# Edge loop of a graph attention layer: half-block row sums and weighing, bias and maxima as matmuls, late sums in the next turn

### Which function is being tuned?

```python
Q, K, V = h @ Wq, h @ Wk, h @ Wv                 # (6250, 8, 32) each, f32
score = einsum('ehd,ehd->eh', K[src], Q[dst]) / sqrt(32) + edge_bias
m = segment_max(score, dst)                      # per destination node
ex = exp(score - m[dst])
denom = segment_sum(ex, dst)
out = segment_sum((ex / denom[dst])[:, :, None] * V[src], dst)   # then @ Wp + bp
# then residual, layer norm, FFN with gelu, residual, layer norm, and a last layer norm
```

### Which lines change?

- The scale 1/sqrt(32) is put into the Q parts in the first stage. The table of biases is stored untransposed, with steps as rows, and is loaded as 8 rows of 128 for a block.
- VectorE's head sums take 4 steps in one instruction instead of 2, and its weighing as well. The instructions that add the bias and subtract the maxima are gone.
- TensorE adds the bias to the transposed scores (a matmul with a 0/1 matrix, `spread`), and makes score + bias - maximum by three matmuls into one PSUM region, which ScalarE's exponential reads directly.
- The gathers of a block are released in two halves of 4 steps, each by the weighing of that half.
- The two late steps of a block (6 and 7) are added and put back at the start of the next turn. TensorE reads the tile numbers of a block in three loads instead of five.
- The order of each engine's work within a turn is changed accordingly, and the first three turns are peeled off the loop.

The core of the diff; lines left out are marked by a line of dots. The first `slot` is that of TensorE, the second that of ScalarE; the orders after `weigh` are those of VectorE.

```diff
-                nc.scalar.activation(q_parts[:, 2 * p:2 * p + 2, 0:DIM], q_two[(KV_TILES + p) % 5], ACT.Copy).then_inc(q_hi, 1)
+                nc.scalar.activation(q_parts[:, 2 * p:2 * p + 2, 0:DIM], q_two[(KV_TILES + p) % 5], ACT.Copy,
+                                     scale=SCALE).then_inc(q_hi, 1)
...
-                V.tensor_tensor(q_rest[p % 3][:], q_two[(KV_TILES + p) % 5], q_parts[:, 2 * p:2 * p + 2, 0:DIM],
-                                ALU.subtract).then_inc(q_rest_ready, 1)
+                V.scalar_tensor_tensor(q_rest[p % 3][:], q_two[(KV_TILES + p) % 5], SCALE, q_parts[:, 2 * p:2 * p + 2, 0:DIM],
+                                       ALU.mult, ALU.subtract).then_inc(q_rest_ready, 1)
...
+        def slots(eng, slot):
+
+            for b in range(PEEL):
+                slot(b, b // RING, b % RING, b == 0, True, True)
+            with eng.Fori(0, TURNS) as k:
+                for q in range(RING):
+                    slot(RING * k + PEEL + q, k + PEEL // RING, q, False, True, True)
+            for b in range(TAIL, BLOCKS):
+                slot(b, b // RING, b % RING, False, b + 1 < BLOCKS, b + 2 < BLOCKS)
...
-                pool.wait_ge(kv_free, b + 1)
-                pool.sem_inc(pool_go, 1)
+                for h in range(2):
+                    pool.wait_ge(x_ready, 2 * b + h + 1)
+                    pool.sem_inc(pool_go, 1)
+                    for j in range(HALF * h, HALF * h + HALF):
+                        nc.gpsimd.indirect_dma_start(
+                            out=kv[:, q * BLK + j, :], out_offset=None, in_=dram["kv"],
+                            in_offset=bass.IndirectOffsetOnAxis(ap=idx[:, q, j:j + 1], axis=0)).then_inc(gathered[q], 16)
+            slots(pool, gather)
...
+            def load_late(b, q):
+                sp.dma_start(late[:, q, :], dram["tile"][:, bass.ds(b * BLK + BY_PE, BLK - BY_PE)]).then_inc(late_in[q], 16)
+
             def load_bias(b, q):
-                sp.dma_start(bias[:, q, :], dram["bias_t"][:, bass.ds(b * BLK, BLK)]).then_inc(bias_in[q], 16)
+                sp.dma_start(bias[q], dram["bias_r"][bass.ds(b * BLK, BLK), :]).then_inc(bias_in[q], 16)
...
-            def turn_score(b, q):
-                pe.wait_ge(score_ready, b + 1)
+            def turn_score(b, turn, q):
+
+                pe.wait_ge(bias_in[q], 16 * turn + 16)
                 pe.sem_inc(pe_go, 1)
-                nc.tensor.transpose(score_t, score[:, q, :], ident[:]).then_inc(score_turned, 1)
+                pe.wait_ge(reduced, 2 * b + 2)
+                nc.tensor.matmul(score_t, score[:], ident[:], start=True, stop=False)
+                nc.tensor.matmul(score_t, spread, bias[q], start=False, stop=True).then_inc(score_turned, 1)
...
-            def turn_max(b):
+            def differences(b, q):
+
+                if not (isinstance(b, int) and b == 0):
+
+                    pe.wait_ge(prob_ready, b)
 
                 pe.wait_ge(max_ready, b + 1)
-                pe.sem_inc(pe_go, 1)
-                nc.tensor.transpose(max_e, seg_max, ident[0:L, 0:L]).then_inc(max_turned, 1)
-
+                nc.tensor.matmul(diff, ident[:], score[:], start=True, stop=False)
+                nc.tensor.matmul(diff, bias[q], spread, start=False, stop=False)
+                nc.tensor.matmul(diff, seg_max, minus, start=False, stop=True).then_inc(diff_ready, 1)
...
+                    pe.wait_ge(x_ready, 2 * b + h + 1 + 6)
+                for j in (j0, j0 + 1):
...
-                nc.tensor.matmul(o_ps[j % 4][:, 0:XC], keep_t[:], t_acc[:, bass.ds(tile[j - BY_PE], 1), :],
-                                 start=False, stop=True).then_inc(summed, 1)
-
+                nc.tensor.matmul(o_ps[j % 4][:, 0:XC], ident[0:NT, :], t_acc[0:NT, bass.ds(tile[j - BY_PE], 1), :],
+                                 start=False, stop=True).then_inc(added, 1)
...
+            def slot(b, turn, q, first, more, more2):
...
+                if not first:
+                    old = regs(late[0:1, q0, :], late_in[q0], t0)
+                    add_sums(b - 1, old, 6)
+                if more:
+                    pick_q(b + 1, q1, 3, regs(tiles[0:1, q1, 6:8], tiles_in[q1], t1))
+                if more2:
+                    hot_rows(t2, q2, 0, n)
+                if not first:
+                    add_sums(b - 1, old, 7)
+                if more2:
+                    ahead = regs(tiles[0:1, q2, 0:6], tiles_in[q2], t2)
                 sums(b, 0, more)
+                if more2:
+                    pick_q(b + 2, q2, 0, ahead[0:2])
+                sums(b, 2, more)
                 if more:
-                    pick_q(b + 1, q1, 3, load_tiles(t1, q1, 3))
-                sums(b, 2, more)
+                    hot_mod(t1, q1, 0, n + (1 if more2 else 0))
                 if more2:
-                    pick_q(b + 2, q2, 0, load_tiles(t2, q2, 0))
+                    pick_q(b + 2, q2, 1, ahead[2:4])
+                if more:
+                    turn_score(b + 1, t1, q1)
                 sums(b, 4, more)
-                if more:
-                    hot_mod(t1, q1, 0, n + (1 if more3 else 0))
-                    turn_score(b + 1, q1)
                 if more2:
-                    pick_q(b + 2, q2, 1, load_tiles(t2, q2, 1))
-                if more3:
-                    hot_rows(b + 3, turn + 1, q, 0, n + 2)
+                    hot_rows(t2, q2, 1, n + 2)
                 sums(b, 6, more)
                 if more:
-                    turn_max(b + 1)
-                    hot_mod(t1, q1, 1, n + (3 if more3 else 1))
-                add_sums(b, tile0, 6)
+                    differences(b + 1, q1)
+                    hot_mod(t1, q1, 1, n + (3 if more2 else 1))
                 if more2:
-                    pick_q(b + 2, q2, 2, load_tiles(t2, q2, 2))
-                add_sums(b, tile0, 7)
+                    pick_q(b + 2, q2, 2, ahead[4:6])
...
+            def slot(b, turn, q, first, more, more2):
...
+                if not first:
+                    old = regs(q0, t0)
+                    put_sums(b - 1, 6, old)
+                if more2:
+                    hot_rows(q2, 0, n)
+                if not first:
+                    copy_cut(b - 1, 6)
+                    put_sums(b - 1, 7, old)
+                    copy_cut(b - 1, 7)
+                if more:
+                    hot_mod(0, n + (1 if more2 else 0))
                 copy_cut(b, 0)
                 copy_cut(b, 1)
                 copy_cut(b, 2)
+                if more2:
+                    hot_rows(q2, 1, n + 2)
+                copy_cut(b, 3)
                 if more:
-                    hot_mod(0, n + (1 if more3 else 0))
-                copy_cut(b, 3)
-                if more3:
-                    hot_rows(q, 0, n + 2)
+                    exponential(b + 1)
+                    hot_mod(1, n + (3 if more2 else 1))
+                    keep_max(b + 1)
                 copy_cut(b, 4)
                 copy_cut(b, 5)
-                if more:
-                    exponential(b + 1)
-                    keep_max(b + 1)
-                put_sums(b, 6, tile)
-                if more:
-                    hot_mod(1, n + (3 if more3 else 1))
-                copy_cut(b, 6)
-                put_sums(b, 7, tile)
-                copy_cut(b, 7)
-
...
+            def multiply(b, turn, q, pair):
+
+                if pair == 0:
+                    dve.wait_ge(gathered[q], BLK * 16 * turn + BLK * 16)
+                if pair % 2 == 0 and not (isinstance(b, int) and b == 0 and pair == 0):
+
+                    dve.wait_ge(reduced, 2 * b + pair // 2)
                 dve.wait_ge(q_ready, 4 * b + pair + 1)
-                V.tensor_tensor(prod[:, pair % 2], kv[:, q * BLK + 2 * pair:q * BLK + 2 * pair + 2, 0:DIM],
+                at = 2 * (pair % 2)
+                V.tensor_tensor(prod[:, at:at + 2, :], kv[:, q * BLK + 2 * pair:q * BLK + 2 * pair + 2, 0:DIM],
                                 q_ps[pair % 2][:], ALU.mult).then_inc(prod_done, 1)
 
...
+            def reduce(b, h):
+
+                dve.wait_ge(prod_done, 4 * b + 2 * h + 2 + 2)
+                if h == 0 and not (isinstance(b, int) and b == 0):
+
+                    dve.wait_ge(diff_ready, b)
+                V.tensor_reduce(score[:, HALF * H * h:HALF * H * (h + 1)],
+                                prod[:].rearrange("p s (h d) -> p (s h) d", d=HD),
                                 axis=AX.X, op=ALU.add).then_inc(reduced, 1)
...
-            def finish_score(b, turn, q):
-                dve.wait_ge(bias_in[q], 16 * turn + 16)
...
-            def subtract_max(b, q):
-                dve.wait_ge(max_turned, b + 1)
-                V.tensor_tensor(diff[:], score[:, q, :], max_e, ALU.subtract).then_inc(diff_ready, 1)
...
+                def weigh(h):
+
+                    dve.wait_ge(sum_made, BLK * b + HALF * h + HALF)
+                    js = slice(HALF * h, HALF * h + HALF)
+                    V.tensor_tensor(
```

(159 more changed lines are left out.)

182 lines of the change are left out of this document (80 added, 102 removed).

### Where does the old version spend its time?

How to read it: one execution, slowest core, us unless ns; L and a number is a source line. 1 busy time by engine, 2 the same in 40 slices (tenths; PEclk the granted TensorE clock), 3 DMA queues, 4 the chain that set the end, 5 groups by cost and what they waited for, 6 DMA issues and landing times. The chain is left out here.

```text
span 2003.9 us, 48900 instructions
## 1 busy us (share of the span) xinstructions
PE 1772.0 (88%) x10178; PEld 1224.6 (61%) x10178; DVE 1655.0 (83%) x3685; ACT 1066.7 (53%) x2579; POOL 1131.0 (56%) x1249
## 2 busy tenths in 40 slices
PE   7968999999999998999999999999934699999997
PEld 5854555555555555555555555555512699999997
DVE  5568998998988998988988898998963588888886
ACT  5554555555555555555555555555531355656554
POOL 3055666666666666666666666666520455555553
PEclk9978999999999999999999999999965799999999
DMA  8626666666666666666666666666534211111110
GB/s 268 220 71 169 189 189 176 187 188 177 192 181 179 187 189 177 189 184 176 189 190 184 178 186 188 185 186 184 168 105 127 67 45 45 46 46 46 46 47 24
DMA packets 159364, 299.04 MB, mean 149 GB/s; under 512 B 54785, under 2 KB 91510, under 8 KB 159333
## 3 DMA queue, kind: packets, MB, share of 16 engines
q0 software_dynamic: 71792, 238.49, 42.1%
q1 hardware_dynamic: 84973, 57.92, 10.0%
q10 hardware_dynamic: 2568, 2.25, 0.4%
HBM read 266.96 MB, written 31.62 MB: 149 GB/s over the span
## 5 line engine op out<-in xcount | busy, mean ns | idle before, releaser
L600 POOL DMA_INDIRECT b_kv<-d_kv,b_idx x880 | 847.7, 963 | 466.8 <-issue 253.8
L773 PE MATMUL b_o_ps<-b_xw,b_sum_w 128*128 128x264 f32 x1760 | 516.8, 417 | 24.9 <-ACT b_lanes L886 19.1
L886 ACT ACTIVATE b_lanes<-b_o_ps 32x264 f32<-32x264 f32 x880 | 325.6, 381 | 322.5 <-DVE t_acc L1014 305.7
L726 PE MATMUL b_q_ps<-q_parts,b_pick_t 128*128 x2640 | 402.0, 283 | 53.2 <-issue 35.9
L956 DVE TENSOR_TENSOR b_prod<-b_kv,b_q_ps 128x512 f32<-128x512 f32 x440 | 300.2, 682 | 124.8 <-DMA b_kv<-d_kv,b_idx 85.8
L726 PEld LDWEIGHTS b_q_ps<-q_parts,b_pick_t 128*128 128x128 bf16 x2640 | 257.0, 97 | 238.7 <-issue 163.2
L773 PEld LDWEIGHTS b_o_ps<-b_xw,b_sum_w 128*128 128x128 f32 x1760 | 303.2, 192 | 136.1 <-issue 41.5
L1002 DVE TENSOR_TENSOR b_xw<-b_kv,b_prob 128x528 f32<-128x528 f32 x440 | 310.9, 706 | 1.4 <-PE b_o_ps L782 1.1
L962 DVE TENSOR_REDUCE b_score<-b_prod 128x16 f32<-128x512 f32 x440 | 299.4, 680 | 4.0
L1014 DVE TENSOR_TENSOR t_acc<-t_acc,b_o_ps 128x264 f32 x660 | 276.4, 419 | 9.4 <-DVE t_acc L1014 0.6
L860 ACT ACTIVATE b_pick_t<-b_hot_ps,b_one 128x512 bf16<-128x512 f32 x221 | 152.0, 688 | 133.6 <-PE b_hot_ps L744 111.6
(11 more groups left out here) (213 smaller groups left out, 2078.6 us busy)
## 6 DMA issues: line engine op xcount, KB each, us to landing
b_kv<-d_kv,b_idx POOLq DMA_INDIRECT x880
d_kv<-a_kvst SPq DMA_DIRECT2D x48, 260.0 KB, 3.5
d_t<-t_acc SPq DMA_DIRECT2D x1, 6445.3 KB
n_t_in<-d_t SPq DMA_DIRECT2D x50, 128.9 KB
n_x_in<-in_x SPq DMA_DIRECT2D x50, 125.0 KB
out<-n_res SPq DMA_DIRECT2D x50, 125.0 KB
a_raw<-in_xT SPq DMA_DIRECT2D x9, 640.0 KB, 7.0
b_lanes<-d_nq SPq DMA_DIRECT2D x111, 32.2 KB
```

Of the source, the lines that this page charges most:

```text
L600: nc.gpsimd.indirect_dma_start(out=kv[:, q * BLK + j, :], out_offset=None, in_=dram["kv"], in_offset=bass.IndirectOffsetOnAxis(ap=idx[:, q ...
L726: last = nc.tensor.matmul(q_ps[pair % 2][:, j % 2, :], pick_t[:, q, j * P:(j + 1) * P], q_parts[:, bass.ds(tile[j % 2], 1), part * DIM:(pa ...
L773: last = nc.tensor.matmul(o_ps[j % 4][:, 0:XC], sum_w[:, j * P:(j + 1) * P], xw[:, j % 4, :], start=True, stop=j < BY_PE)
L886: nc.scalar.activation(lanes[96:P, j, :], o_ps[j % 4][96:P, 0:XC], ACT.Copy).then_inc(cut_copied, 1)
```

### How long did it take before?

| what | value |
|---|---|
| time, median of 3 runs | 2006.48 us (2004.63 to 2008.32) |
| profiled execution: its time, its span | 2005.64 us, 2003.9 us |
| busy share of the span | PE 88%, DVE 83%, POOL 56%, ACT 53% |
| PE: matmuls / weight loads | 1772.0 us in 10178 / 1224.6 us in 10178 |
| POOL: row gathers of the edge loop (L600) | 847.7 us in 880 |
| granted TensorE clock, mean | 0.956 of full speed |
| HBM traffic | 299.04 MB, mean 149 GB/s |

### What did the forecast say?

TensorE was to bound the loop at 11.0 + 0.5 us, taken as 11.45 us a block: 0.45 us less times 110 blocks, about 50 us less, giving 1956 us, range 1912 to 2004 us.

### Did it help?

Change in run time: +4.4%.

The changed kernel takes 2097.0 us (median of 4, 2092.8 to 2100.0) against 2007.4 us before (median of 4): ratio 1.0444, 95% interval 1.0419 to 1.0469. It is 4.4% slower, 90 us, where 50 us less had been forecast.

A forecast was written before the change was run, and what follows sets the result against it.

The forecast's parts named there:

- TensorE then bounds the loop, at 11.0 + 0.5 us: Edge loop: TensorE's 11.0 us busy a block plus 0.5 us sets the block, taken as 11.45 us, if gaps stay small.
- The forecast of 0.6 us for the new matmuls: TensorE, each block: f32 matmuls of some 1.2 us replace 0.57 us of transposes, so 0.6 us more.
- a small gain from fewer register loads: TensorE, each block: fewer register loads give back some of the 0.6 us added; no size of its own.
- VectorE's wait for gathered rows: VectorE, each block: releasing gathers by half blocks gives them several microseconds of slack, so 0.7 us of wait should vanish.
- VectorE's work: VectorE, each block: two instructions of 0.22 us, a 0.2 us wait and fixed parts go, leaving about 9.9 us.
- POOL's pace: POOL, each block: 8 gathers at 0.96 us plus 0.29 us of issue are 10.0 us; the rest is waiting.
- The other side that was named: TensorE keeps gaps of 0.9 us a block under 0.6 us of new matmuls: 12.1 us, about 2030 us; slower, chance 0.14.

### Why was the prediction wrong?

**The main cause.** The change put ScalarE's copy of step 3 behind a one-hot activation whose input TensorE makes right ahead of its sums of steps 6 and 7. The sums of step 7 need the buffer that this copy frees. So in every block TensorE waits 0.55 us for ScalarE, which has just waited for TensorE; and TensorE's clock, lower with this wait, makes its work longer by about as much (below). With this copy alone moved ahead of the activation the changed kernel took 2000.6 us in place of 2097.0 us; with this order alone put into the old kernel, that one took 2088.1 us in place of 2008.4 us. The Trainium skill, "PSUM — Partial Sum Buffer", section "Engine vs sequencer instructions", states that ScalarE's queue is strictly first in, first out; the trace agrees: the copy started at 904.85 us, after the activation, though its data were there at 903.46 us.

**The step that failed: "TensorE then bounds the loop, at 11.0 + 0.5 us, if the late sums in the next turn keep its gaps small".** The prediction adds up TensorE's work for a block and takes the gaps between as near nothing. It weighed the orders of TensorE and VectorE and said nothing of ScalarE's new order. ScalarE was busy only 56% of the loop before, but that share tells nothing of the order: in the changed kernel ScalarE sat idle for 1.24 us ahead of the activation, and for the last 0.67 us of that the copy's data lay ready. TensorE's gaps stayed at 0.97 us a block. Waits of its sums for ScalarE's copies rose in them from 0.18 to 0.66 us, while the other gaps fell from 0.78 to 0.31 us: what the new order saved, the new wait filled. Nor was the sum reached without that wait: with the copy moved the block took 11.96 us, not 11.45, since 0.58 us of gaps stayed, the least in any kernel run here.

**The clock doubled the price.** The prediction said nothing of TensorE's clock. In the loop it fell from a mean of 0.99 to 0.96 with the change; with the copy moved it was 1.00. Busy time of the changed kernel in slices of 2 us (PE, PEld, DVE, ACT, POOL, then clock, DMA share, GB/s):

```profile
904.00:906.00 2.00, 1.46 (x7) 0.95 (x6) 1.65 (x4) 1.07 (x2) 1.50 (x2) 1.00 0.80 209
906.00:908.00 2.00, 2.00 (x16) 1.49 (x16) 1.01 (x1) 0.98 (x3) 0.95 (x1) 0.86 0.75 231
908.00:910.00 2.00, 2.00 (x9) 1.36 (x8) 1.97 (x3) 1.07 (x4) 0.00 (x0) 0.50 0.39 127
910.00:912.00 2.00, 2.00 (x9) 1.07 (x8) 1.07 (x2) 0.92 (x2) 1.53 (x2) 0.79 0.15 23
```

The clock falls to 0.50, the 1.2 GHz level, some 2 us after the wait of 0.55 us, and six picking matmuls take 1.49 us there (from 909.04 us) where the same six take 0.90 us in the next turn, at the full clock. From 400 to 1400 us there are 23 such falls in the changed kernel, five in the old one, and none with the copy moved. Of the 0.86 us a block that moving the copy returns, 0.39 us are idle time of TensorE and 0.47 us busy time at the higher clock. In the old kernel with the late copy the two were 0.31 and 0.48 us. Not every such wait is followed by a fall, and without the two bias matmuls the clock stayed at 1.00 though the wait of 0.54 us was there in every block; what decides it is open.

**The forecast of 0.6 us for the new matmuls was too low, but they are not the cause.** It took 0.12 us for a pass with new weights from a long run of such passes. Here a pass took 0.17 us on the mean from start to start: the five matmuls need 1.7 us where the two transposes needed 0.5 us, so 1.2 us more. By busy time it is 0.9 us a block (11.38 us with the copy moved, 10.46 us with bias and maxima back on VectorE as well). That TensorE's work came out near the forecast 11.5 us all the same is two errors that cancel: the rest of the change took some 0.5 us off it (10.46 us against 10.98 us before), where a small gain from fewer register loads had been reckoned. Yet with bias and maxima back on VectorE the late copy held the time at 2062.3 us, and with the copy moved as well it was 1985.9 us against 2000.6 us: they cost 15 us, about a tenth of 1.2 us times 110.

The weight loads of three of the five matmuls, in the changed kernel from 400 to 1400 us:

```profile
L780 PEld LDWEIGHTS b_turn_ps<-b_score,b_ident 128*128 128x128 f32 x156 | 29.6, 190 | 5.1
L781 PEld LDWEIGHTS b_turn_ps<-b_lanes 8*128 8x128 f32 x156 | 22.8, 183 | 5.3
L751 PEld LDWEIGHTS b_turn_ps<-b_lanes 8*64 8x64 f32 x156 | 14.5, 129 | 13.4 <-issue 13.4
```

The Trainium skill, "TensorE: Matmul & The Clock Gate", section "LDWEIGHTS (loading the stationary operand)", says that a weight load takes its time by columns, not by rows; the trace agrees: 183 ns for 8 rows of 128 columns (the bias in the differences), 190 ns for 128 rows of 128, 129 ns for 8 rows of 64. The matmul with eight rows was no cheaper either: 294 ns, against 296 ns for 64 rows.

**What was right.** The prediction said that VectorE's wait for gathered rows, 0.7 us a block before, would vanish, and it did. VectorE's work was to fall to about 9.9 us a block; it fell from 10.6 to 10.0 us. Neither shortened the block here: in the changed kernel VectorE waited 1.34 us a block for the differences, and when three score buffers took this wait away, the time stayed at 2094.7 us.

**A limit that was set too low.** The prediction took POOL's pace as 10.0 us a block, from gathers of 0.96 us each when they had pauses between blocks. With the copy moved and bias and maxima back on VectorE hardly a pause was left: a gather took 1.095 us on the mean there, and with 0.30 us of issue eight of them need 11.2 us of a block of 11.8 us. So even that kernel, 1.1% faster than the old one, had some 0.6 us a block left at most by its gathers; whether they set its time was not tested. The change itself has a part in their length: a gather that started while VectorE was weighing ended only 0.8 us after the weighing did, and weighing by four steps made this instruction 1.25 us long where it was 0.71 us.

**The other side that was named** had the right shape: gaps of TensorE that stay at 0.9 us a block while its work grows, 2030 us. It had neither the wait behind the gaps nor the size, for it, too, left the clock out. Whether the half-block release, the weighing by four steps or the late sums are each worth something alone was not run.

### What carries over to other kernels?

Where several engines run fixed programs, read the order of the idle one as closely as that of the busy one: ask of each instruction whether it stands behind one that waits for an engine which, a moment later, will wait for this instruction. Here the copy, which only frees a buffer, belonged ahead of an activation whose input was not yet made. The longest wait in the table need not be the costly one: 1.34 us a block on VectorE was free, and 0.55 us a block on TensorE, some 43 us in 1000 us, cost 80 to 96 us of the whole, about half of it by the clock.

### What did the runs show of the hardware?

- A recurring wait of 0.55 us on TensorE came with stretches at half clock of 3 to 7 us and a mean clock of 0.96 over 1000 us of the loop, in the changed kernel and in the old kernel with the late copy alike. With the copy moved, 0.47 us a block of busy time and 0.39 us of idle time came back. The wait alone does not decide it: without the two bias matmuls it stayed, and the clock was 1.00.
- Indirect gathers on POOL were lengthened by VectorE's weighing. Their median was 0.946 us in the kernel before, in the changed one, and with the copy moved and bias and maxima on VectorE; the mean was 0.963, 1.022 and 1.095 us. Every gather longer than 1.06 us in these three started during a weighing and ended 0.8 us after it. From 400 to 1400 us 32 of 670, 76 of 624 and 146 of 678 gathers were so lengthened. The longest took 1.47 us before, when a weighing lasted 0.71 us, and 2.0 us after, when it lasted 1.25 us. Why the weighing does this and the head sums do not is open.
